# Embedding gathers of a CIN kernel in smaller lots: one table tensor, fields spread over the partitions

### Which function is being tuned?

```python
B, M, D = 512, 40, 16
e = jnp.stack([tbl_0[ids[:, 0]], ..., tbl_39[ids[:, 39]]], axis=1)   # 512 x 40 x 16
x, outputs = e, []
for k in (k0, k1, k2):            # 128x40x40, 128x128x40, 128x128x40
    x = jnp.einsum('bhd,bmd,ohm->bod', x, e, k)
    outputs.append(jnp.sum(x, axis=-1))
h = jnp.concatenate([jnp.concatenate(outputs, axis=1), dense_ctx], axis=1)
h = jnp.maximum(h @ W_top1 + b_top1, 0.0)
h = jnp.maximum(h @ W_top2 + b_top2, 0.0)
y = h @ W_top3
```

### What does the change do?

All tables are laid end to end in one tensor, and GpSimd adds the field's first row to each id, so that one indirect DMA can read a different field on each group of partitions. The first two chunks of tile 0 get 10 gathers each (4 fields x 32 samples); everything else comes as half tiles of 64 samples, 20 gathers each (2 fields x 64 samples). The parts stay with their groups of partitions, padded to 32 rows per group, and are turned by transposes of 32x32 (64 for each of the two first chunks) or 64x64 (32 per half tile, once in each even chunk). The copy out of PSUM writes `x0s` in order and reads with a stride, instead of the other way round. The second half of tile 0 is gathered in 6 gathers ahead of the blocks and 14 in its first 20 slots. The warming matmuls go from 30 to 16. In the diff, a "..." after a removed line stands for more removed lines of the function printed above; VectorE's splits are renamed and reshaped in the same way as ScalarE's.

```diff
-XK = PARTS * M
+XK = P
+QUICK = CHUNKS
+QK = M // QUICK
+QB = P // QUICK
+ROWS = P // QUICK
+HT = 2
+HK = M // HT
+HROWS = P // HT
+LOTS = TILES * HT
...
 SHARE = "YZYZYZYZYZ"
-AHEAD = 10
-GATHER_AT = [(CHUNKS - 1) * SLOTS + m * SLOTS // AHEAD for m in range(AHEAD)]
-GATHER_AT += [(m - AHEAD) * 10 // 3 for m in range(AHEAD, M)]
 BLK_BANKS = 4
 TMP_RING = 4
...
+AT_SPLIT = 25
+HALF_SLOTS = TSLOTS // 2
+GATHER_FROM = AT_SPLIT + 5
+GATHER_AT = [GATHER_FROM + j * 37 // 10 for j in range(HK)]
+FIRST_AHEAD = 6
+FIRST_AT = [j * 20 // (HK - FIRST_AHEAD) for j in range(HK - FIRST_AHEAD)]
 AT_L3 = 29
 L3_STEP = 5
 AT_L3_END = AT_L3 + M // L3_STEP
-FIRST = 32
-WARM = 30
+WARM = 16
...
         items += [(AT_U1, "U1", 0), (AT_PICK, "PICK", 0)]
-    if q == CHUNKS - 2 and not last:
-        items += [(at, "T", i) for i, at in enumerate(AT_TURN)]
+    if q % 2 == 0 and not (last and q == CHUNKS - 2):
+        items += [(AT_TURN, "T", 0)]
...
                     if not (last and q == CHUNKS - 1):
                         shift(t * CHUNKS + (q + 1), (q + 1) % CHUNKS, misc_count(t, q, "U1", 0, last))
                         spread((q + 1) % 2, misc_count(t, q, "PICK", 0, last))
-                    if q == CHUNKS - 2 and not last:
...
+                    if q % 2 == 1 and not last:
+                        h = 2 + q // 2
+                        load_ids(bass.ds(t * (HT * P) + h * P, P), lot(t, h))
             sp.wait_ge(s_zero, 5)
             spread(0, BASE + 2)
+            load_ids(slice(P, 2 * P), lot(0, 1))
             tile_loop(sp, tile)
...
         @block.gpsimd
         def _(pool):
-            pool.sem_inc(s_add, BASE)
-            def gather(m, s):
+            for s in (s_add, s_rows):
+                pool.sem_inc(s, BASE)
+            def gather_first(c, k):
                 nc.gpsimd.indirect_dma_start(
-                    emb[:, m * D:(m + 1) * D], None, t_[f"tbl_{m}"],
-                    bass.IndirectOffsetOnAxis(ap=ids_now[:, m:m + 1], axis=0)).then_inc(s, 16)
-            def tile(t, last):
+                    emb_first[:, c, k, :], None, t_["tables"],
+                    bass.IndirectOffsetOnAxis(ap=rows_first[:, c * QK + k:c * QK + k + 1], axis=0)
+                    ).then_inc(s_emb_first[c], 16)
+            def gather(k):
+                nc.gpsimd.indirect_dma_start(
+                    emb[:, k // QK, k % QK, :], None, t_["tables"],
+                    bass.IndirectOffsetOnAxis(ap=rows_now[:, k:k + 1], axis=0)).then_inc(s_gather, 16)
+            def ahead(t, h):
+                wait_alone(pool, s_ids, t * (HT * 16) + (h + 1) * 16)
...
+                wait_alone(pool, s_rows, lot(t, h))
+            def tile(t, last, first=False):
                 for k in range(TSLOTS):
+                    q, s = divmod(k, SLOTS)
                     if share(k) == "Z" and not first_of(k):
                         n = k // BLOCKS
...
                                                 ALU.add).then_inc(s_add, 1)
-                    if not last and k in GATHER_AT:
...
+                    near = k % HALF_SLOTS
+                    if first and k < HALF_SLOTS:
+                        for j, at in enumerate(FIRST_AT):
+                            if at == k:
+                                gather(FIRST_AHEAD + j)
+                    elif near + HALF_SLOTS in GATHER_AT and not (last and k >= HALF_SLOTS):
+                        gather(GATHER_AT.index(near + HALF_SLOTS))
...
+            nc.gpsimd.tensor_tensor(rows_first[:, :], ids_first[:, 0, :], ids_first[:, 1, :],
+                                    ALU.add).then_inc(s_rows_first, 1)
+            pool.wait_ge(s_rows_first, 1)
+            for c in range(2):
+                for k in range(QK):
+                    gather_first(c, k)
+            ahead(0, 1)
+            for k in range(FIRST_AHEAD):
+                gather(k)
+            tile(0, False, True)
+            with pool.Fori(1, TILES - 1) as t:
+                tile(t, False)
+            tile(TILES - 1, True)
...
-            def split0(t, part=2):
...
+            emb_dm = emb[:, :, :, :].rearrange("p f k d -> p d f k")
+            x0_bd = x0s[:, :].rearrange("p (b d) -> p b d", d=D)
+            def split0_first(c):
+                act.wait_ge(s_pads, 1)
+                act.wait_ge(s_emb_first[c], QK * 16)
+                nc.scalar.copy(parts_first[:, c, :, 0:QK],
+                               emb_first[:, c, :, :].rearrange("p k d -> p d k")).then_inc(s_first0, 1)
+            def split1_first(c):
+                act.wait_ge(s_first_rest, c + 1)
+                nc.scalar.copy(parts_first[:, c, :, QK:2 * QK], rest_first[:, c, :, :]).then_inc(s_first1, 1)
+            def took_turned_first(c):
+                act.wait_ge(s_turned, c + 1)
+                nc.scalar.copy(x0_bd[:, c * QB:(c + 1) * QB, :],
+                               ps[:, c, :].bitcast(BF16)[:, 0:D * QB].rearrange("p (d b) -> p b d", d=D)
+                               ).then_inc(s_x0s, 1)
+            def split0(t, h):
+                if h == 1:
+                    wait_alone(act, s_pads, 2)
+                wait_alone(act, s_gather, t * (M * 16) + h * (HK * 16))
+                nc.scalar.copy(parts[:, :, :, 0:QK], emb_dm).then_inc(s_part0, 1)
+            def split1(t, h):
+                wait_alone(act, s_rest, lot(t, h))
+                nc.scalar.copy(parts[:, :, :, QK:2 * QK], rest[:, :, :, :]).then_inc(s_part1, 1)
+            def took_turned(h):
+                nc.scalar.copy(x0_bd[:, h % HT * HROWS:(h % HT + 1) * HROWS, :],
+                               ps[:, U1_BANK, :].bitcast(BF16).rearrange("p (d b) -> p b d", d=D)
+                               ).then_inc(s_took, 1)
...
-            split1(0, 0)
...
+            split0_first(0)
+            split1_first(0)
+            took_turned_first(0)
             took_u1(0, MISC, BASE + 1)
             took_pick(0, BASE, BASE + 2)
-            for i in range(D // DT):
-                took_turned(i, i, slice(CH // D, P), s_x0s)
+            split0_first(1)
+            split1_first(1)
+            took_turned_first(1)
             lead_x1(0, 0)
             tile_loop(act, tile)
...
                                         ALU.subtract).then_inc(s_k1l, 1)
-            emb_dm = emb[:, :].rearrange("p (m d) -> p d m", m=M)
...
+            emb_dm = emb[:, :, :, :].rearrange("p f k d -> p d f k")
...
                 pe.wait_ge(s_took, value - 1)
-            def turn(i, bank, s):
...
+            def turn_first(c):
+                out = ps[:, c, :].bitcast(BF16)
+                pe.wait_ge(s_first_parts, c + 1)
+                for d in range(D):
+                    for f in range(QUICK):
+                        rows = slice(f * ROWS, (f + 1) * ROWS)
+                        last = nc.tensor.transpose(out[rows, d * QB:(d + 1) * QB], parts_first[rows, c, d, :],
+                                                   ident_b[rows, rows])
+                last.then_inc(s_turned, 1)
+            def turn():
+                out = ps[:, U1_BANK, :].bitcast(BF16)
+                for d in range(D):
+                    for f in range(HT):
+                        rows = slice(f * HROWS, (f + 1) * HROWS)
+                        last = nc.tensor.transpose(out[rows, d * HROWS:(d + 1) * HROWS],
+                                                   parts[rows, d, :, :].rearrange("p f k -> p (f k)"),
+                                                   ident_b[rows, rows])
+                last.then_inc(s_misc, 1)
...
                         if what == "PICK":
                             turn_back((q + 1) % CHUNKS, value)
                         if what == "T":
-                            pe.wait_ge(s_parts, t + (BASE + 2))
-                            bank_free(value)
-                            turn(i, MISC, s_misc)
+                            wait_alone(pe, s_parts, lot(t, 1 + q // 2))
...
                 layer1(0, 0, i)
                 if i + 2 < K1B:
                     shifted(i + 2)
-            pe.wait_ge(s_x0s, 2 * (D // DT))
+            turn_first(1)
+            pe.wait_ge(s_x0s, 2)
...
-    a = {f"tbl_{m}": inputs[f"tbl_{m}"] for m in range(M)}
-    a["ids"] = np.concatenate([inputs["ids"], inputs["ids"][B - P:]])
+    tables = [inputs[f"tbl_{m}"] for m in range(M)]
+    a = {"tables": np.concatenate(tables)}
+    starts = np.cumsum([0] + [len(x) for x in tables[:-1]]).astype(np.int32)
+    ids = inputs["ids"]
+    first = ids[0:2 * QB].reshape(2, QB, QUICK, QK).transpose(2, 1, 0, 3).reshape(P, 2 * QK)
+    first_starts = np.broadcast_to(starts.reshape(QUICK, 1, 1, QK), (QUICK, QB, 2, QK)).reshape(P, 2 * QK)
+    a["ids_first"] = np.stack([first, first_starts], axis=1)
+    lots = ids.reshape(LOTS, HROWS, HT, HK).transpose(0, 2, 1, 3).reshape(LOTS * P, HK)
+    a["ids"] = np.concatenate([lots[P:], lots[-P:]])
+    a["base"] = np.broadcast_to(starts.reshape(HT, 1, HK), (HT, HROWS, HK)).reshape(P, HK)
     a["dense"] = inputs["dense_ctx"].T
```

(138 more changed lines are left out.)

### What does the profiler show before the change?

One profiled execution on the slowest core, in us unless ns is written; L12 is line 12 of the kernel. 1 busy time (PEld: TensorE's weight loads), 2 busy tenths in 40 slices (PEclk: granted clock), 3 DMA queues, 4 the chain that ended last, 5 costly groups with the idle time before them and its releaser, 6 DMA issues.

```text
span 770.2 us, 16395 instructions
## 1 busy us (share of the span) xinstructions
PE 687.8 (89%) x2827; PEld 486.1 (63%) x2827; DVE 563.4 (73%) x1510; ACT 480.1 (62%) x1437; POOL 498.4 (65%) x430
## 2 busy tenths in 40 slices
PE   0047999998899899998898999997999999999998
PEld 0033676765678677765677676764677777777763
DVE  3103789898684889988684988987876898989900
ACT  2005567678863676778754676778756676768712
POOL 6775588893674788883673888983774565655600
PEclk9997999999999999999999999999999999999999
DMA  8400202120120303030110303030210211110000
GB/s 311 120 6 10 82 20 81 21 89 11 43 58 6 92 12 94 8 95 5 57 43 6 96 7 95 12 91 3 75 26 27 70 38 58 47 49 2 0 2 0
DMA packets 34541, 37.93 MB, mean 49 GB/s; under 512 B 17549, under 2 KB 20781, under 8 KB 34166
## 3 DMA queue, kind: packets, MB, share of 16 engines
q1 hardware_dynamic: 28982, 35.31, 14.3%
q0 software_dynamic: 5440, 1.40, 2.0%
HBM read 9.56 MB, written 0.00 MB: 12 GB/s over the span
## 4 chain that ended last, share of the span: by engine, by line
PE 75%; issue 8%; POOL 5%; DVE 4%; ACT 4%; DMA 1%; DVEq 1%; SPq 0%; POOLq 0%; ACTq 0%
PE ps L720 50%; PE ps L686 12%; POOL emb L344 5%; PE ps L701 5%; PE ps L695 4%; DVE acc L613 3%; ACT x0s L408 2%; PE ps L788 2%; ACT tmp_z L452 1%; PE ps L812 1%; DMA v<-u 1%; DVEq L245 1%; PE ps L657 0%; DVE parts L551 0%; DVE p L555 0%
## 5 line engine op out<-in xcount | busy, mean ns | idle before, releaser
L355 POOL TENSOR_TENSOR acc<-acc,tmp_z 128x512 f32<-128x512 f32 x256 | 331.7, 1296 | 189.8 <-ACT tmp_z L452 174.2
L452 ACT ACTIVATE tmp_z<-ps,x0t 128x128 f32<-128x128 f32 x1024 | 294.7, 374 | 135.6 <-PE ps L720 113.5
L613 DVE SCALAR_TENSOR_TENSOR acc<-ps,x0t,acc 128x128 f32<-128x128 f32 x1152 | 326.1, 343 | 60.6 <-PE ps L720 46.2
L720 PE MATMUL ps<-k1h,x1h 128*128 128x512 f32 x640 | 307.7, 481 | 8.4 <-DVE acc L613 4.8
L720 PE MATMUL ps<-k1l,x1h 128*128 128x512 f32 x640 | 254.0, 397 | 0.0
L720 PE MATMUL ps<-k1h,x1l 128*128 128x512 f32 x640 | 253.3, 396 | 0.0
L344 POOL DMA_INDIRECT emb<-in_tbl,ids_now x170 | 166.5, 980 | 45.3 <-issue 21.0
L720 PEld LDWEIGHTS ps<-k1h,x1h 128*128 128x128 f32 x640 | 121.0, 189 | 73.6 <-DVE acc L613 35.8
L720 PEld LDWEIGHTS ps<-k1l,x1h 128*128 128x128 f32 x640 | 121.5, 190 | 41.1 <-issue 18.6
L720 PEld LDWEIGHTS ps<-k1h,x1l 128*128 128x128 f32 x640 | 121.2, 189 | 29.7
L686 PE MATMUL ps<-p,k0w 120*128 120x512 f32 x224 | 117.5, 606 | 2.2 <-DVE p L555 2.0
(11 more groups left out here) (50 smaller groups left out, 206.5 us busy)
## 6 DMA issues: line engine op xcount, KB each, us to landing
v<-u SPq DMA_DIRECT2D x315, 80.0 KB
emb<-in_tbl,ids_now POOLq DMA_INDIRECT x170, 2.7
k1raw<-in_k SPq DMA_DIRECT2D x1, 2560.0 KB, 12.5
k2w<-in_k SPq DMA_DIRECT2D x1, 2560.0 KB, 18.8
diag<-x0t SPq DMA_DIRECT2D x128, 10.0 KB
w<-in_W_top SPq DMA_DIRECT2D x1, 768.0 KB, 20.2
consts<-in_consts SPq DMA_DIRECT2D x1, 564.0 KB, 4.1
w<-in_W_top SPq DMA_DIRECT2D x1, 512.0 KB, 19.9
```

The costliest lines, as they stand in the source:

```text
L355: nc.gpsimd.tensor_tensor(acc[:, n % 2, ACC:, :], acc[:, n % 2, ACC:, :], tmp_z[:, (adds(k) - 1) % TMP_RING, :, :], ALU.add).then_inc(s_ad ...
L452: last_ = nc.scalar.activation(out[:, r, :], ps[:, k % BLK_BANKS, r * H:(r + 1) * H], ACT.Copy, scale=x0t[:, q % 2, n, m:m + 1])
L613: nc.vector.scalar_tensor_tensor(out=out, in0=src, scalar=factor, in1=out, op0=ALU.mult, op1=ALU.add).then_inc(s_y4, 1)
L720: mm = nc.tensor.matmul(ps[:, k % BLK_BANKS, :], x_[:, q % 2, cols], w_[:, R * b:R * (b + 1), :].rearrange("p m o -> p (m o)"), start=(i = ...
```

### What were the times without the change?

| what | value |
|---|---|
| time, median of 3 | 769.75 us |
| time of the profiled execution | 771.99 us |
| its span | 770.2 us |
| mean granted TensorE clock | 0.984 |
| TensorE matmul busy | 687.8 us, 89% |
| VectorE busy | 563.4 us, 73% |
| ScalarE busy | 480.1 us, 62% |
| GpSimd busy | 498.4 us, 65% |
| chain that ended last: TensorE, GpSimd's gathers (L344) | 75%, 5% |
| matmul busy in 80 to 120 us, in 160 to 200 us | 39.52 of 40 us, 34.30 of 40 us |
| GpSimd's adds (L355) | 256, mean 1296 ns |

### Did it help?

New time over old: 0.9405, so faster.

The changed kernel takes 722.73 us (median of 4, 721.03 to 728.98) against 769.55 us before (median of 4): ratio 0.9405, 95% interval 0.9363 to 0.9447. That is 46.8 us faster, where 25 were forecast, and outside the range of 734 to 756.

What follows compares the result with a forecast made beforehand. It took GpSimd's gathers to bound the start and TensorE, except for stalls at copies of the turned tile, to bound the rest: 770 - 28 (start) + 5 (first chunk) + 10 (transposes) - 12 (copy) = 745 us, range 734 to 756.

Steps and rivals of the forecast that it cites:

- 10 us net for the 224 transposes of 64x64: Seven half tiles on TensorE: 16 us of small transposes in place of 5.3 us of large ones, 10 us more.
- credited the start with 28 us: Before the first block of layer two: turn 35.5 us earlier, part given back, blocks beginning near 49 us, 28 us earlier.
- credited the new copy with 12 us: Copy of turned tiles: one at a time with contiguous writes returns most TensorE stalls, some 12 us over three tiles.
- GpSimd's gathers bound the start: Start: 40 gathers at 1.33 us hold the first block until 77.11; with 10, the split ends near 24.5 us.
- small turns and the second turn give back 6 to 8 us at the start: Start: 64 small transposes in place of 16 cost 2 to 3 us, second turn and its copy 4 to 5 us.
- the first chunk would lose 5 us to crowded gathers: First chunk: 14 gathers and 8 adds take GpSimd 29 us; ScalarE's split at slot 25 waits, costing 5 us.
- 224 transposes of 64x64 cost 16 us: Seven half tiles with 32 transposes each, at an estimated 0.07 us apiece, make 16 us of TensorE.

### Why was the prediction too cautious, point by point?

**The main cause.** The profiled span shrank by 49.3 us, and 34.6 of them lie at the start: the first block of layer two begins at 42.52 us instead of 77.11. Nearly all of that comes from fewer gathers ahead of the first turn, the transposes that bring the fields onto the partitions. GpSimd starts a gather about every 1.25 us, or 2.3 us where it is slowest; 40 stood ahead of the first turn before and 10 after. With 30 idle gathers put back ahead of the first lot and all else as changed, the first block began at 74.63 us, 32.1 us later, and the kernel took 753.95 us instead of 722.73. The second cause is the order in which ScalarE copies the turned values from PSUM: writing them in order takes 1.01 us for 1024 bf16 values per partition, writing them 32 bytes apart took 4.53 us. That edit alone made the old kernel 16.5 us faster (769.96 to 753.44), and undoing it alone in the new one, for the half tiles, cost 24.4 us (747.14). The old kernel with the new copy order and the new kernel with 40 gathers in front take the same time, 753.4 and 754.0 us: these two causes make up the whole gain, 16.5 + 31.2 = 47.7 us against the measured 46.8. Counted from the first block on, the span is 693.1 us before, 676.7 us in the old kernel with the new copy order and 678.4 us in the changed kernel, so the smaller lots by themselves shortened nothing behind the start.

**Which steps failed.** The forecast saw both causes and mis-sized three terms of its sum, all in the same direction: it charged 10 us net for the 224 transposes of 64x64, which cost about 1.5; it credited the start with 28 us, which brought 34.6; and it credited the new copy with 12 us, where the chunks concerned gained 19.0. In the points below, a turning chunk is one in which a turn falls; the old kernel has three of them.

**That GpSimd's gathers bound the start: right.** The prediction had the first turn at 24.5 us, the trace has 26.07. It took VectorE's work on the weights, until 22.9 us, as what ends last. In the kernel after that work ran until 24.52 us, and the last gather of the lot landed at 24.17 and let the split begin. That gather, issued at 15.13 us amid the loads of the weights, took 9.04 us to land instead of the 2.4 us that the prediction took from a quiet stretch (2.27 us in the run with 30 more gathers, once those loads were over). That this error of 6.6 us cost next to nothing is luck: VectorE, 1.6 us later than before, would have held the split up until nearly the same time.

**That small turns and the second turn give back 6 to 8 us at the start: wrong, a mis-sized term.** The 64 transposes of 32x32 took 0.73 us, where 2 to 3 us more than before were charged, and the 1.4 us from the start of the second turn (39.56) to ScalarE's cast of layer one's result (40.96) stood where 4 to 5 us were charged. From the first turn to the first block it is 16.45 us, against 17.07 before: nothing was given back. The start brought 34.6 us instead of 28.

**That the first chunk would lose 5 us to crowded gathers: right in size and cause, less so in path.** It has 14 gathers and 8 adds of GpSimd in 20 slots and grew from 39.03 to 43.58 us, 4.6 us; the chain runs through GpSimd's gathers and adds from 47.5 to 71 us. The forecast had ScalarE's split wait for the last gather; it did, for 1.5 us. TensorE waited for something else: 2.8 us for VectorE's sum (`x2t`), which came late because GpSimd's adds queued among the gathers. That this chunk also carries a turn, 0.62 us, is in the 4.6 us; with slow copies it took 46.69 us. No run changed the gathers' places, so the attribution rests on the chain and the waits.

**That 224 transposes of 64x64 cost 16 us: the term that was furthest off.** The prediction took 0.07 us apiece, an estimate that no run shows. The 32 of a half tile took 0.62 us, 0.019 us apiece, so 7 x 0.62 = 4.3 us; issuing them twice made the kernel 4.9 us slower. The large transposes they replace were priced too high as well, at 0.11 us: the row of eight that gave this price ran at 60.04 us, after TensorE had stood idle for 1.9 us, at a granted clock of 0.64 (60 to 61 us). At a granted 1.00 eight take 0.46 us, so all 48 take 48 x 0.058 = 2.8 us. The net cost is 1.5 us, not 10. The Trainium skill, "TensorEngine Tiling (Array Packing)", section "The Solution", says that the array can be set up as four independent 64x64 tiles or sixteen of 32x32. The traces show about a third of a large transpose's time for one of 64x64, and 0.011 us for one of 32x32, but not which of them ran at the same time.

**That one ordered copy returns 12 us of stalls: right in kind, too small.** TensorE's waits for the copy were 12.2 us in the old kernel (4.9 before transposes, 7.3 before the next contraction), just the size forecast, and all of them went. But the three turning chunks became 7.9, 7.8 and 3.3 us shorter, 19.0 us together. Besides those waits the forecast left out TensorE's busy time, which fell by 4.8 us: after one such wait of 2.4 us, at 196.92 us, the old kernel's matmuls follow one another every 0.43 us for some 3 us instead of every 0.23, at the lower of the clock's two levels, 1.2 instead of 2.4 GHz. The granted clock was 0.96 over the first two of these chunks before and 1.00 after. In the third it was 1.00 before and 0.96 after, and there the gain was only 3.3 us. With the copy's order changed alone, the three chunks gained 16.8 us: 12.2 of idle time and 4.6 of busy time.

The sum with measured terms is 770.2 - 34.6 + 4.6 - 19.0 - 0.3 = 720.9 us, the span. The new transposes are no term of it: they lie within the chunks' lengths.

### What carries over to other kernels?

Count the indirect DMAs ahead of the first useful result, each at its issue time on GpSimd: a lot spread over the partitions (several fields for few samples) brings the same first result with a quarter of them. Before you accept a long copy, compare its time per value with another copy's of the same size, and turn the order so that SBUF is written in sequence. A wait of TensorE can cost more than its own length: here 12.2 us of waits for a copy came with 4.6 us of longer busy time. Take the price of an instruction from a row at the clock at which it will run, and if no row has its form, give the term a wide range.

### What did the runs show of the hardware?

- **The side of a stride decides.** ScalarE wrote 1024 bf16 values per partition 32 bytes apart in 4534 ns; it wrote them in order, reading PSUM 128 bytes apart (after), in 1012 ns. The old kernel with the new order reads PSUM 256 bytes apart and writes runs of 8 values, 16 bytes, that start 32 bytes apart, and takes 1012 ns too. The strided read cost nothing that shows: 512 bf16 values read 64 bytes apart took 585 ns, and a plain copy of 512 fp32 values 597 ns. The Trainium skill, "SBUF — State Buffer", section "Door 1: The DMA port swizzle", says that SBUF works in lines of 16 bytes and that each access that crosses to a new line pays a penalty. The traces agree: 32 bytes apart, every value lies in a line of its own, and the write is slow; in runs of 16 bytes it is as fast as in order.
- **Small transposes are cheap.** 64 of 32x32 took 0.73 us, while 16 large ones took 1.09 us in the old kernel with the new copy order (its chain), both at a granted clock of 1.00. For the values that they move they are not cheaper: two half tiles in 64x64 take 1.24 us, the whole tile in 16 large ones 0.92 to 1.09 us.

```profile
60.23 1.09 PE ps L657 x16
```

- **A gather lands late amid bulk loads.** 9.04 us amid the loads of the weights, 2.27 to 2.40 us in quiet stretches. The same lot, issued 39.5 us later by the 30 gathers in front, landed in 2.27 us.
- **The clock moved 2 us at the end, where nothing was changed.** Stretches of the kernel before, then after (us; busy us and count of TensorE, its weight loads, VectorE, ScalarE, GpSimd; granted clock, DMA share, GB/s):

```profile
737.00:770.00 33.00, 30.96 (x125) 17.40 (x123) 0.00 (x0) 6.00 (x10) 0.00 (x0) 0.96 0.00 1
```

```profile
690.10:720.90 30.80, 28.60 (x122) 16.69 (x122) 0.00 (x0) 5.11 (x9) 0.00 (x0) 1.00 0.00 1
```

  The same dense layers, after a pause of TensorE ahead of the last contraction, ran at a granted 0.96 before and at 1.00 after. The wait ahead of that contraction was 1.0 us before and 0.6 us after; behind it the contraction's two matmuls and the next four took 4.4 us against 2.7, that is part of the time at 1.2 instead of 2.4 GHz.
